# Attention products in halves of 256 queries, spread over the groups of exponentials, with 17 places for probabilities

### What is the reference?

```python
x = x + L0_attn(layernorm(x))          # a memory layer with one gradient step
x = x + L0_ffn(layernorm(x))           # eight experts
# L1_attn, on layernorm(x), q and k turned by a rotary embedding:
scores = einsum('bhqd,bhkd->bhqk', q, k) / sqrt(16)
probs = softmax(scores, axis=-1)       # 16 heads x 4096 x 4096
attn = einsum('bhqk,bhkd->bhqd', probs, v)
x = x + (attn.transpose(0, 2, 1, 3).reshape(B, S, 256) @ Wo + bo)
x = x + layernorm(x) @ sign(weight).T
```

### Which lines change?

A tile's products are done in two halves of 256 queries. `HALVES_BY` says how many halves of the block have been issued by the group n whose products follow; a period of ten groups has 1, 1, 1, 3, 2, 1, 1, 2, 1, 3 of them (none with the block's first group instead of one). The tile counter `pv_s` rises after a tile's second half. The ring has five regions and 17 places instead of four and 14, so an exponential waits for the products of the group five before it instead of four.

```diff
--- before.py
+++ after.py
@@ -56,8 +56,10 @@
 SIZES = (4, 3, 3, 3, 4, 3, 3, 3, 3, 3) * 4
 NGRP = len(SIZES)
 FIRST = tuple(sum(SIZES[:n]) for n in range(NGRP))
-RINGS = (0, 4, 7, 11)
-RING = 14
+SPREAD = (1, 2, 3, 6, 8, 9, 10, 12, 13, 16)
+HALVES_BY = (0,) + tuple(16 * (n // 10) + SPREAD[n % 10] for n in range(1, NGRP))
+RINGS = (0, 4, 7, 10, 13)
+RING = 17
 ACC = 7
 AHEAD = 4
 DEN_MIN = 2.0 ** -86
@@ -763,12 +765,14 @@
                                        q_sb[j][0:QKROWS, h, :], start=True, stop=True)
                 mm.then_inc(sc_s, 1)
 
-            def products(par, t):
-
+            def half_products(par, t, half):
+
+                cols = slice(half * (CH // 2), (half + 1) * (CH // 2))
                 for h in range(GH):
-                    mm = pe.matmul(ps[VW * h:VW * (h + 1), ACC, :], v_sb[par][:, t, h * VW:(h + 1) * VW], prob[:, place(t * GH + h), :],
-                                   start=(t == 0), stop=(t == KT - 1))
-                mm.then_inc(pv_s, 1)
+                    mm = pe.matmul(ps[VW * h:VW * (h + 1), ACC, cols], v_sb[par][:, t, h * VW:(h + 1) * VW], prob[:, place(t * GH + h), cols],
+                                   start=(t == 0 and half == 0), stop=(t == KT - 1), skip_group_check=True)
+                if half == 1:
+                    mm.then_inc(pv_s, 1)
 
             def block_of_queries(u, loaded, gg, par, j, after):
 
@@ -779,17 +783,17 @@
                     pe.wait_ge(exp_s, u * NGRP + (n - 1 + AHEAD))
                     scores(n, par, j)
                     if n >= 2 or after:
-                        for t in tiles_done(n - 2):
-                            if t == 0:
+                        for i in halves_by(n - 2):
+                            if i == 0:
                                 pe.wait_ge(v_in[par], (gg // 2 + 1) * 16)
                                 pe.wait_ge(o_s, u + 1)
-                            products(par, t % KT)
+                            half_products(par, i // 2, i % 2)
 
             def last_products(gg, par):
                 pe.wait_ge(exp_s, (gg + 1) * NC * NGRP + AHEAD)
                 for n in (NGRP - 2, NGRP - 1):
-                    for t in tiles_done(n):
-                        products(par, t)
+                    for i in halves_by(n):
+                        half_products(par, i // 2, i % 2)
 
             def straight_attention():
 
@@ -805,12 +809,12 @@
                         scores(n, g % 2, j)
                         if n >= 2 or u >= 1:
                             owner = (u if n >= 2 else u - 1) // NC
-                            for t in tiles_done(n - 2):
-                                if t == 0:
+                            for i in halves_by(n - 2):
+                                if i == 0:
                                     if u % NC == 0:
                                         pe.wait_ge(v_in[g % 2], (g // 2 + 1) * 16)
                                     pe.wait_ge(o_s, u + 1)
-                                products(owner % 2, t % KT)
+                                half_products(owner % 2, i // 2, i % 2)
                 last_products(NG - 1, (NG - 1) % 2)
 
             def attention(run):
@@ -992,7 +996,7 @@
                 for n in range(NGRP):
                     act.wait_ge(sc_s, u * NGRP + (n + 1))
                     act.wait_ge(pv_s, u * KT + (room_free(n) + 1 + 3))
-                    ring, bank = RINGS[n % 4], bank_of(n)
+                    ring, bank = RINGS[n % len(RINGS)], bank_of(n)
                     act.activation(prob[:, ring:ring + SIZES[n], :], ps[:, bank:bank + SIZES[n], :],
                                    ACT.Exp, scale=DK ** -0.5).then_inc(exp_s, 1)
 
@@ -1437,18 +1441,19 @@
 def place(unit):
 
     n = max(i for i in range(NGRP) if FIRST[i] <= unit)
-    return RINGS[n % 4] + unit - FIRST[n]
-
-
-def tiles_done(n):
-
-    before, now = (FIRST[n] - UNITS, FIRST[n] + SIZES[n] - UNITS) if n < 0 else (FIRST[n], FIRST[n] + SIZES[n])
-    return range(before // GH, now // GH)
+    return RINGS[n % len(RINGS)] + unit - FIRST[n]
+
+
+def halves_by(n):
+
+    n %= NGRP
+    return range(HALVES_BY[n - 1] if n else 0, HALVES_BY[n])
 
 
 def room_free(n):
 
-    return tile_of(n - 4) if n >= 4 else tile_of(n - 4 + NGRP) - KT
+    n -= len(RINGS)
+    return tile_of(n) if n >= 0 else tile_of(n + NGRP) - KT
 
 
 _INS = ['L0_attn_x', 'L0_attn_Wk', 'L0_attn_bk', 'L0_attn_Wq', 'L0_attn_bq', 'L0_attn_Wv', 'L0_attn_bv', 'L0_attn_Wlr', 'L0_attn_blr',
```

### Where does the old version spend its time?

The page is one execution under the profiler, slowest core; times in us unless marked ns, Lnnn a source line. Parts: engine busy times, 40 slices in busy tenths (PEclk is TensorE's granted clock), DMA queues, the critical chain, the costliest instruction groups (busy, mean ns, idle before and its releaser), DMA issues.

```text
span 2927.4 us, 62545 instructions
## 1 busy us (share of the span) xinstructions
PE 2666.4 (91%) x27180; PEld 1108.4 (38%) x27180; DVE 811.5 (28%) x1721; ACT 2062.9 (70%) x1553; POOL 177.0 (6%) x86
## 2 busy tenths in 40 slices
PE   6999796969696999999999999999999999999977
PEld 3555433334343333333333333333333333333336
DVE  4555667575755000100001001100010001000137
ACT  2333102020203999999999999999999999999951
POOL 2011003030303000000000000000000000000011
PEclk9999898989897999999999999999999999999998
DMA  3000103030305800000600000150000000000222
GB/s 118 29 29 29 43 8 123 7 122 7 108 7 117 133 11 11 16 15 11 84 16 15 11 11 16 27 72 11 12 19 11 11 13 18 11 11 15 97 78 72
DMA packets 101090, 115.03 MB, mean 39 GB/s; under 512 B 12426, under 2 KB 79256, under 8 KB 100760
## 3 DMA queue, kind: packets, MB, share of 16 engines
q1 hardware_dynamic: 99530, 110.21, 15.2%
q10 hardware_dynamic: 1302, 1.05, 0.1%
HBM read 68.78 MB, written 42.43 MB: 38 GB/s over the span
## 4 chain that ended last, share of the span: by engine, by line
PE 36%; issue 26%; ACT 25%; DVE 11%; DMA 1%; SPq 0%; DVEq 0%; POOL 0%; ACTq 0%; POOLq 0%
ACT room L996 23%; PE ps L762 10%; PE ps L769 7%; PE ps L548 7%; PE ps L693 6%; PE ps L622 2%; PE ps L529 2%; DVE room L1305 1%; PE ps L662 1%; ACT room L874 1%; DVE room L1104 1%; DVE room L1357 1%; DVE room L1148 1%; PE ps L853 1%; DVE ln_stats L1083 1%
## 5 line engine op out<-in xcount | busy, mean ns | idle before, releaser
L996 ACT ACTIVATE room<-ps 128x1536 f32<-128x1536 f32 (+1 forms) x1280 | 1851.0, 1542 | 46.1 <-PE ps L762 45.8
L762 PE MATMUL ps<-room 99*32 99x512 bf16 x16384 | 1114.2, 381 | 67.6 <-DMA room<-shift_rows 22.6
L769 PE MATMUL ps<-room 128*32 128x512 f32 x8192 | 1066.2, 595 | 9.5 <-DVE room L1357 8.4
L762 PEld LDWEIGHTS ps<-room 99*32 99x32 bf16 x16384 | 405.8, 95 | 1025.8 <-ACT room L996 613.9
L1357 DVE COPY room<-ps 128x512 f32<-128x512 f32 x32 | 22.1, 691 | 1734.4 <-PE ps L769 1734.4
L874 ACT ACTIVATE room<-ps 128x1024 f32<-128x1024 f32 (+2 forms) x81 | 74.3, 932 | 560.8 <-PE ps L529 532.9
L548 PE MATMUL ps<-room 128*128 128x512 f32 x640 | 304.3, 632 | 49.5 <-DVE room L1241 27.8
L769 PEld LDWEIGHTS ps<-room 128*32 128x32 f32 x8192 | 247.0, 110 | 231.0 <-DVE room L1357 21.2
L693 PE MATMUL ps<-room 128*128 128x512 f32 x512 | 227.3, 601 | 8.4 <-DVE room L1290 8.4
L548 PEld LDWEIGHTS ps<-room 128*128 128x128 f32 x640 | 127.9, 205 | 210.2 <-issue 177.2
L529 PE MATMUL ps<-ident,room 128*128 128x128 f32 (+2 forms) x650 | 102.3, 310 | 90.1 <-DVE room L1104 48.7
(11 more groups left out here) (125 smaller groups left out, 1031.6 us busy)
## 6 DMA issues: line engine op xcount, KB each, us to landing
room<-q_parts SPq DMA_DIRECT2D x192, 64.0 KB
room<-k_parts SPq DMA_DIRECT2D x24, 384.0 KB
room<-in_L_attn_x SPq DMA_DIRECT2D x16, 512.0 KB, 3.9
v_scratch<-room SPq DMA_DIRECT2D x8, 1024.0 KB, 4.6
room<-v_scratch SPq DMA_DIRECT2D x8, 1024.0 KB, 13.6
attn_scratch<-room SPq DMA_DIRECT2D x256, 32.0 KB, 1.7
room<-attn_scratch SPq DMA_DIRECT2D x16, 512.0 KB, 7.3
k_parts<-room SPq DMA_DIRECT2D x48, 128.0 KB, 3.1
```

What stands on the lines that cost most here:

```text
L762: mm = pe.matmul(ps[VW * c:VW * (c + 1), bank_of(n) + i, :], k_sb[par][0:QKROWS, h, keys], q_sb[j][0:QKROWS, h, :], start=True, stop=True)
L769: mm = pe.matmul(ps[VW * h:VW * (h + 1), ACC, :], v_sb[par][:, t, h * VW:(h + 1) * VW], prob[:, place(t * GH + h), :], start=(t == 0), sto ...
L996: act.activation(prob[:, ring:ring + SIZES[n], :], ps[:, bank:bank + SIZES[n], :], ACT.Exp, scale=DK ** -0.5).then_inc(exp_s, 1)
```

### What were the times without the change?

| what | before |
|---|---|
| time, median of 3 runs | 2931.03 us (2926.56 to 2932.5) |
| the profiled execution | 2929.24 us, its span 2927.4 us, mean granted clock 0.961 |
| busy over the span | PE 91%, PEld 38%, ACT 70%, DVE 28%, POOL 6% |
| exponentials, L996, 1280 | 1851.0 us busy, first starts at 939.1 us, last at 2819.8 us |
| one of 128x1536 (1024 of them), one of 128x2048 (256) | 1458 ns, 1875 ns |
| ACT idle before L996 | 46.1 us; 31 of these pieces last 0.42 to 0.52 us and sum to about 13.5 us |
| scores, L762, 16384 matmuls | 1114.2 us busy |
| products, L769, 8192 matmuls | 1066.2 us busy |
| copy of bank 7, L1357, 32 | 691 ns each |
| 2000 to 2200 us: ACT, PE busy | 198.28 us, 195.30 us of 200, granted clock 1.00 |

### Faster or slower?

Run time stayed within half a per cent, up by 0.42%.

| | before | changed |
|---|---|---|
| time, median of 6 runs each | 2931.0 us | 2942.43 us (2939.44 to 2948.87) |
| ratio, 95% interval | | 1.0042, 1.0028 to 1.0056 |
| span of the profiled execution | 2927.4 us | 2937.9 us |
| attention stage, first exponential's start to last one's end | 1882.2 us | 1895.4 us |
| ScalarE idle before exponentials | 46.1 us | 59.1 us |

The kernel became slower, by 11.4 us between the medians (0.42% by the ratio of the runs), where 2907 us was predicted. These lines of the changed kernel's page answer to the table of before: busy time, the instruction queue, and the groups.

What follows compares the result with a forecast made beforehand. The prediction took ScalarE's back-to-back exponentials in the attention stage to bound the kernel. It summed 2931 - 13.5 (seams between blocks) - 10 (hidden waits within blocks) = 2907 us, range 2886 to 2925.

Steps and rivals of the forecast that it cites:

- ScalarE bounds the stage, and only its idle time can be won: Attention stage: ScalarE's 1280 exponentials run back to back; only its 46.1 us idle and short hidden waits can be won.
- The seams come back, 13.5 us: Between blocks: late scores leave ScalarE standing 0.43 us, 31 times; the new schedule was to return nearly all 13.5 us.
- Hidden waits between exponentials give back 10 us: Within a block: longer distances between exponentials, if all late scores, would give 26 us; four tenths taken, 10 us.
- A half costs half, so TensorE keeps up: Within blocks: TensorE needs about 13.7 us in ten groups of 14.45 us, if a half product costs half a tile.
- The rival that was named: TensorE's products: a half costs 0.50 us instead of 0.43; 45 us less the seams, about 2962 us; slower given 0.09.
- The 13.7 us of TensorE for ten groups: Within blocks: TensorE's predicted time for eight tiles and 32 units, against ten groups of 14.45 us.
- Halves double the instructions and weight loads of the products: TensorE's products: the strongest way to slower; sixteen halves could add 1.1 us to ten groups, making 14.8 us against 14.45.

### Why was the prediction wrong?

The main cause of the measured outcome: splitting the products adds 16384 instructions to TensorE's stream, and while a group of heads is being loaded the DMA engines are too full to fetch that stream in time. TensorE stands still at ends of blocks of 256 instructions, and ScalarE with it. In the load near 1440 us two packets of TensorE's instruction queue came 18 us apart, where they come every 7 us with that load cut. ScalarE's waits beside the three loads grew from 17.3 to 43.6 us, a loss of 26.3 us, against 13.5 us won at the seams, where ScalarE had stood for 0.43 us at each change of block. With the halves alone, in the old order and with the old ring, the kernel took 2961.0 us, 30.2 us over before; with the loads of two head groups cut to 128 tokens the changed kernel fell by 29.6 us and the kernel before by only 11.9 us.

The rates fit. With nothing in its way TensorE goes through 256 instructions in 9.7 us of the old kernel (49152 records of the stage are 192 such blocks in 32 times 58.24 us) and in 7.2 us of the new one (65536 records, 256 blocks, 32 times 57.8 us). Beside the loads its stops ended at 1445.06, 1458.06 and 1468.38 us, so a block came every 13.0 and 10.3 us. Both streams need blocks faster than they came, the old one only a little and the new one by much. The old stopped once in each of the first two loads (2.86 and 3.81 us) and twice in the third (3.35 and 0.55 us), the new one three times in each.

Step by step:

- **ScalarE bounds the stage, and only its idle time can be won.** Right. The exponentials were busy 1851.0 us before and 1851.7 after; all that moved is idle time.
- **The seams come back, 13.5 us.** Right as to the mechanism: no gap of 0.43 us is left, and blocks follow each other every 57.8 us instead of 58.24. With the order changed for whole tiles, without the split, the kernel took 2921.8 us, 9.0 us less than before.
- **Hidden waits between exponentials give back 10 us.** Wrong. Ten exponentials took 14.45 us within a block before, and 14.45 us after. The longer distances of 1.43 us, read as late scores, did not go when the load of TensorE was evened out (one is seen after the change from 1500.25 to 1501.68 us), so the change won nothing of them. The argument took an unexplained spread for a wait; whether ScalarE itself makes it stays open.
- **A half costs half, so TensorE keeps up.** Right in the steady stretches: the halves alone lengthened a block from 58.24 to 58.31 us, 2 us in the stage. The rival that was named, 0.50 us for a half and 45 us in all, did not happen. (The 13.7 us of TensorE for ten groups comes to 13.8 from its own terms, eight tiles of 0.86 us and 32 units at 0.65 us for three; this changes nothing in the forecast, which has no term from it.)
- **"Halves double the instructions and weight loads of the products" was costed only as TensorE's own time.** This is the step that failed. The price of instructions fell in the stretches where the DMA engines were full, on a path that the sum did not hold. The trace of before already showed it: a wait of 4.52 us of ScalarE at 1445 us, with the matmuls behind it released by "issue" after 3.81 us, and DMA engines full from 1430 to 1450 us (shares of 1.04 and 1.09). These pieces of the 46.1 us were counted as idle time that stays the same, though the change made one thing larger that they hang on.

The sum with what was measured: 2931 - 13.5 for the seams, 0 instead of -10 for the hidden part, +26.3 for the waits beside the loads, which is 2943.8 us; 2942.4 was measured. The work behind the stage took 102.7 us instead of 106.1 in the two profiled executions, which no experiment looked into; with the halves in the old order it took 106.0 us, so the split alone does not make it shorter.

What stays open: the wider ring was never run alone. No exponential of either trace is shown as waiting for its places, and the halves with order and ring together gained 18.6 us over the halves alone, of which the gaps at the seams are 14. Nor was it tried to space the loads out while keeping them whole.

### What carries over to other kernels?

Count the instructions that a change adds to an engine, not only its busy time: a stream that unrolls thousands of small matmuls is itself a DMA load, and it is served worst where the bulk loads are. Look for idle time put down to "issue" in the middle of a run of like instructions, and count the instructions from one such stop to the next; if it is the same number each time, fetching is the first thing to suspect; look then at when the packets of the instruction queue come. Splitting work finer made these stops longer here. Reordering whole instructions got about two thirds of the seams' 13.5 us without that price: 2921.8 us, 9.0 less than before, with whole tiles and only the first product of each block one group later, against 2942.4 us for the order together with the split.

### What did the runs show of the hardware?

- Fetching of instructions and data loads share the DMA engines, and a full load delays the fetch: two packets of TensorE's instruction queue lay 18 us apart beside a load, and 7 us with that load cut. TensorE's stops lasted 5.56 and 4.09 us there, and with the loads cut ScalarE shows no gap there.
- Little lies ready ahead of TensorE. The last packet before the stop began at 1423 to 1424 us in the changed kernel and at 1420 to 1421 us in the kernel before; TensorE stopped at 1439.5 and at 1440.5 us, some 16 and 20 us later. At 7.2 and 9.7 us a block that is about two blocks in both, an estimate of what lay ready.
- A stop is followed by slow work. This is TensorE in the kernel before, ahead of its stop near 1440 us, at its end, and 2 us behind it (start, length, matmuls):

```profile
1435.65 0.82 PE L762 MATMUL ps<-room 99*32 99x512 bf16 x12
...
1444.27 1.04 PE L762 MATMUL ps<-room 99*32 99x512 bf16 x6 [3.81 <-issue]
...
1446.38 1.64 PE L762 MATMUL ps<-room 99*32 99x512 bf16 x12
```

Twelve score matmuls took 1.64 us instead of 0.82, and the granted clock was 0.83 over 1440 to 1450 us and 1.00 over the ten us before, in both kernels: between its two levels of 1.2 and 2.4 GHz, TensorE spent about a third of those ten microseconds at the lower one, having stood for 3.81 us in the kernel before and 5.56 us in the changed one. The Trainium skill, "TensorE: Matmul & The Clock Gate", "Part 1: The HAM clock gate (the "warmup" mystery)", has the array fall to 1.2 GHz when it was idle; the trace agrees. The waits of ScalarE soon behind a stop, 0.84 us at 1448.06 us before and 1.56 us at 1462.55 us in the changed kernel, are probably of this kind, which no run separates; they are within the sums above.
